# Seven expert tiles a step, new token groups, score maxima over two banks, and 64 by 64 products that turn the attention result

## The edit

Groups are of 4, 4, 3, 3 and 2 chunks (again 99 tiles), seven tile slots make a step, and the first tile of a group may come from slot -2 of its step on. VectorE takes the score maxima of both banks in one instruction, and the subtraction likewise. The attention result is turned by 16 products of 64 x 64 instead of 4 transposes of 128 x 128, so that the output projection is 4 products over all 128 rows instead of 16 over 64. The orders of work within a step are written anew on every engine (TensorE's is shown in part), and the loops after the steps go by tile number.

```diff
-GROUPS = [(0, 4), (4, 8), (8, 12), (12, 15), (15, 16)]
-FIRST_SLOT = -6
-GATHER_AFTER = (1, 2, 2, 2, 2, 2)
+GROUPS = [(0, 4), (4, 8), (8, 11), (11, 14), (14, 16)]
+FIRST_SLOT = -2
+GATHER_AFTER = (1, 1, 1, 1, 1, 2, 2)
...
-SLOTS = 6
+SLOTS = 7
...
             def probs(n, i):
-                act.wait_ge(v_sub, at(n, CB, 2 * i + 2))
-                p2 = pr[:, 2 * i:2 * i + 2, :, :].rearrange("q b g k -> q (b g k)")
+                act.wait_ge(v_sub, at(n, NEXP, i + 1))
+                p2 = pr[:, i, :, :, :].rearrange("q r g k -> q (r g k)")
...
             def o_t(n):
                 act.wait_ge(p_ot, n + 1)
...
-                o = ps[:, M1, :].rearrange("f (i j q) -> f i j q", j=J, q=S)
-                for j in range(J):
-                    last = act.activation(oT[:, :, j, :], o[:, :, j, :], ACT.Identity, bias=bv_s[:, j:j + 1])
-                last.then_inc(a_ot, 1)
+                act.activation(oT[:, :], ps[:, M1, :], ACT.Identity, bias=bv_s[:, 0:1]).then_inc(a_ot, 1)
...
-            def scores(m, u, r):
-
-                s4 = ps[:, SC1 if r else SC0, :].rearrange("q (a k) -> q a k", k=S)
-                dve.wait_ge(p_s, at(m, CB, 2 * u + r + 1))
-                dve.reduce_max(smax[:, r, :], s4, AX.X).then_inc(v_max, 1)
-                dve.wait_ge(v_max, at(m, CB, 2 * u + r + 1))
+            def scores(m, u):
+                s4 = ps[:, SC0:SC1 + 1, :].rearrange("q r (a k) -> q (r a) k", k=S)
+                dve.wait_ge(p_s, at(m, CB, 2 * u + 2))
+                dve.reduce_max(smax[:, :], s4, AX.X).then_inc(v_max, 1)
+                dve.wait_ge(v_max, at(m, NEXP, u + 1))
                 if m:
                     dve.wait_ge(p_pt, at(m - 1, CB, 2 * u + 2))
-                part_of = pr[:, 2 * u:2 * u + 2, 2 * r:2 * r + 2, :].rearrange("q b g (p k) -> q b (g p) k", k=S)
-                dve.tensor_tensor(part_of, s4.rearrange("q (b a) k -> q b a k", b=2),
-                                  bc(smax[:, r, :].rearrange("q (b a) -> q b a", b=2), 3, S),
+                dve.tensor_tensor(pr[:, u, :, :, :].rearrange("q r g (p k) -> q (r g p) k", k=S), s4, bc(smax[:, :], 2, S),
                                   ALU.subtract).then_inc(v_sub, 1)
...
             def o_t(n):
                 pe.wait_ge(v_norm, at(n, 2, 2))
                 if live(n - 1):
-                    pe.wait_ge(v_sh, at(n - 1, SHARED, 2))
-                elif live(n - 2):
-                    pe.wait_ge(v_part, n - 1)
-                for i in range(CT):
-                    last = pe.transpose(ps[:, M1, P * i:P * i + P],
-                                        on[:, 2 * i:2 * i + 2, :].rearrange("q b f -> q (b f)"), ident)
+                    pe.wait_ge(v_part, n)
+                for b in range(CB):
+                    for j in range(J):
+                        rows = slice(S * j, S * j + S)
+                        last = pe.matmul(ps[rows, M1, S * b:S * b + S], on[rows, b, :],
+                                         cst[rows, C_IDENT + S * j:C_IDENT + S * j + S], start=True, stop=True)
                 last.then_inc(p_ot, 1)
 
             def attn_out(n):
                 pe.wait_ge(a_ot, n + 1)
...
                 for i in range(CT):
-                    for j in range(J):
-                        for half in range(2):
-                            last = pe.matmul(ps[S * half:S * half + S, M1, P * i:P * i + P], oT[:, i, j, :],
-                                             wo_s[:, half, j, :], start=(j == 0), stop=(j == J - 1))
+                    last = pe.matmul(ps[:, M1, P * i:P * i + P], oT[:, P * i:P * i + P], wo_s[:, :], start=True, stop=True)
                 last.then_inc(p_ao, 1)
...
             def step(s):
                 c0, c1, c2, c3, q = s, s - 1, s - 2, s - 3, SLOTS * s
+                if q - 3 in TILE_AT:
+                    tile_x(TILE_AT[q - 3], q - 6)
+                if q - 6 in TILE_AT:
+                    tile_down(TILE_AT[q - 6])
+                if q - 5 in TILE_AT:
+                    tile_up(TILE_AT[q - 5], q - 3)
+                if live(c2):
+                    probs_t(c2, 2)
+                if live(c1):
+                    scores(c1, 0)
...
-            tile_rows(LAST_STEP + 1)
-            for q in range(LAST_STEP, LAST_SLOT + 1):
-                if q + 2 in TILE_AT:
-                    tile_rows(q + 2)
-                if q + 1 in TILE_AT:
-                    tile_first(q + 1)
-                tile_second(q)
+            turned, up = TURNED, UP
+            for t in range(DOWN, TILES):
+                while turned < min(t + 3, TILES):
+                    if turned - up >= 2:
+                        tile_first(up)
+                        up += 1
+                    tile_rows(turned)
+                    turned += 1
+                while up < min(t + 2, TILES):
+                    tile_first(up)
+                    up += 1
+                tile_second(t)
```

More of the change, by code:

```diff
@@ L110, in at @@
     return chunk * per_chunk + k
[L113 to L120, removed]
+STEPS = NC + 3
 def live(c):
@@ L130, in done, with bank_x, bank_x2 @@
     return sum(1 for s in TILE_AT if s <= q)
+ROWS_LOADED, WEIGHTS_LOADED, STORED = done(SLOTS * (STEPS - 1) + 5), done(SLOTS * (STEPS - 1) + 6), done(SLOTS * (STEPS - 1) - 1)
+TURNED, UP, DOWN = done(SLOTS * (STEPS - 1) + 3), done(SLOTS * (STEPS - 1) + 1), done(SLOTS * (STEPS - 1))
+COPIED, SIGMOID = done(SLOTS * (STEPS - 1) + 3), done(SLOTS * (STEPS - 1) + 1)
+SUMMED, MULTIPLIED = done(SLOTS * (STEPS - 1)), done(SLOTS * (STEPS - 1) - 1)
+def bank_x(t):
+    return SC0 if t >= TURNED and (t - TURNED) % 2 == 0 else TA
+def bank_x2(t):
+    return SC1 if t >= DOWN and (t - DOWN) % 2 == 0 else TB
 def build(nc, x, ctxT, mask, g_x, g_f, wqT, wkT, wvT, woT, bq, bk, bv, bo, gateT, wcat, sw1T,
@@ L263, in build, with late_chunks @@
         late = [c for k in sorted(COMBINE_AT) if k >= STEPS - 2 for c in COMBINE_AT[k]]
-        def late_chunks(q):
-            return [c for i, c in enumerate(late) if min(LAST_STEP + 1 + 5 * i, LAST_SLOT) == q]
+        def late_chunks(t):
+            return [c for i, c in enumerate(late) if min(SUMMED + 1 + 4 * i, TILES - 1) == t]
         block = ctx.enter_context(nc.Block())
@@ L276, in build @@
             (bo_s[:, :], bo.partition_broadcast(P)), (gate_s[:, :], gateT)]
-        back_loads += [(wo_l[S * h:S * h + S, :, :], woT) for h in range(2)]
-        back_loads += [(bv_s[S * h:S * h + S, :], bv) for h in range(2)]
+        back_loads += [(wo_l[:, :], woT), (bv_s[:, :], bv)]
         shared_loads = [(sw1_s[:, :, :], sw1T), (sw2_s[:, :, :], sw2T), (sw3_s[:, :, :], sw3T)]
@@ L394, in step @@
                         sp.dma_start(dst, src).then_inc(s_shared, 16)
-                if q - 2 in TILE_AT:
-                    rows_load(TILE_AT[q - 2])
-                if q - 1 in TILE_AT:
-                    weights_load(TILE_AT[q - 1])
+                if q - 7 in TILE_AT:
+                    tile_store(TILE_AT[q - 7])
+                if q in TILE_AT:
+                    weights_load(TILE_AT[q])
+                if q - 6 in TILE_AT:
+                    tile_store(TILE_AT[q - 6])
+                if q - 1 in TILE_AT:
+                    rows_load(TILE_AT[q - 1])
+                for c in COMBINE_AT.get(s - 2, []):
+                    store(c)
+                if q + 1 in TILE_AT:
+                    weights_load(TILE_AT[q + 1])
+                if q - 5 in TILE_AT:
+                    tile_store(TILE_AT[q - 5])
+                if q + 2 in TILE_AT:
+                    weights_load(TILE_AT[q + 2])
+                if q in TILE_AT:
+                    rows_load(TILE_AT[q])
+                if q + 1 in TILE_AT:
+                    rows_load(TILE_AT[q + 1])
                 if live(s + 1):
@@ L402, in step @@
                     load_ctx(s)
[L403 to L410, removed]
-                if q + 1 in TILE_AT:
-                    weights_load(TILE_AT[q + 1])
+                if q + 3 in TILE_AT:
+                    weights_load(TILE_AT[q + 3])
+                if q - 4 in TILE_AT:
+                    tile_store(TILE_AT[q - 4])
+                if q + 2 in TILE_AT:
+                    rows_load(TILE_AT[q + 2])
+                if q + 4 in TILE_AT:
+                    weights_load(TILE_AT[q + 4])
+                if q + 3 in TILE_AT:
+                    rows_load(TILE_AT[q + 3])
                 if live(s + 1):
                     load_x(s + 1)
[L415 to L418, removed]
-                if q + 2 in TILE_AT:
[L420 to L434, removed]
                 if q - 3 in TILE_AT:
@@ L437, in step @@
                 if q + 4 in TILE_AT:
-                    weights_load(TILE_AT[q + 4])
+                    rows_load(TILE_AT[q + 4])
                 if q - 2 in TILE_AT:
                     tile_store(TILE_AT[q - 2])
+                if q + 5 in TILE_AT:
+                    weights_load(TILE_AT[q + 5])
+                if q - 1 in TILE_AT:
+                    tile_store(TILE_AT[q - 1])
```

(257 more changed lines are left out.)

234 lines of the change are left out of this document (51 added, 183 removed).

## What the kernel has to compute

```python
x = x + tanh(g_xattn) * attention(layernorm(x), ctx, ctx, mask)   # 16 heads, softmax, then @ wo.T + bo
t = layernorm(x)
score = softmax(t @ gate_w.T); weights, idx = top_k(score, 2)
xs = t[:, None, :] * weights[:, :, None]
for e in range(8):
    h  = silu(xs @ w1[e].T + b1[e])
    x2 = h @ w2[e].T + b2[e]
    x3 = xs @ w3[e].T + b3[e]
    y += sum(x2 * x3 * (idx == e), axis=1)
z = silu(t @ sw1.T) * (t @ sw2.T) @ sw3.T
x = x + tanh(g_ffn) * (y + z)
```

## The kernel as it stood

| | before |
|---|---|
| median of 3 runs | 733.67 us (732.16 to 740.0) |
| profiled execution | 735.14 us, span 733.3 us |
| TensorE busy | 612.5 us, 84% |
| VectorE busy | 477.0 us, 65% |
| ScalarE busy | 449.2 us, 61% |
| GpSimd busy | 397.8 us, 54% |
| chain that ended last | TensorE 66%, VectorE 12%, DMA 6%, ScalarE 5%, issue 5%, GpSimd 4% |

### Profiler output for the unedited kernel

One profiled execution on the slowest core, in us unless ns is written; L12 is line 12 of the kernel. 1 busy time (PEld: TensorE's weight loads), 2 busy tenths in 40 slices (PEclk: granted clock), 3 DMA queues, 4 the chain that ended last, 5 costly groups with the idle time before them and its releaser, 6 DMA issues.

```text
span 733.3 us, 19409 instructions
## 1 busy us (share of the span) xinstructions
PE 612.5 (84%) x6820; PEld 498.0 (68%) x6820; DVE 477.0 (65%) x1355; ACT 449.2 (61%) x808; POOL 397.8 (54%) x449
## 2 busy tenths in 40 slices
PE   1588998998799999989999999899998875776620
PEld 0365776766678887868787878687877653666620
DVE  1345777778766867786767787977775745445441
ACT  2366787877678787867787878677747241333210
POOL 2010264264444545363577676757677776567673
PEclk9998999999999999999999999999999979899875
DMA  3257335154534544444354555454545464899941
GB/s 107 98 208 272 121 120 191 50 172 156 156 102 131 146 136 140 146 105 143 115 157 148 166 151 167 131 148 137 164 146 158 139 165 137 250 306 262 296 133 57
DMA packets 99711, 114.24 MB, mean 156 GB/s; under 512 B 11552, under 2 KB 65440, under 8 KB 99616
## 3 DMA queue, kind: packets, MB, share of 16 engines
q1 hardware_dynamic: 77760, 69.01, 31.9%
q10 hardware_dynamic: 13664, 27.21, 10.7%
q0 software_dynamic: 8192, 16.79, 7.6%
HBM read 68.54 MB, written 44.43 MB: 154 GB/s over the span
## 4 chain that ended last, share of the span: by engine, by line
PE 66%; DVE 12%; DMA 6%; issue 5%; ACT 5%; POOL 4%; SPq 2%; POOLq 0%; ACTq 0%; DVEq 0%
PE ps L1196 7%; PE ps L1118 7%; PE ps L1104 7%; PE ps L1320 4%; PE ps L1143 4%; PE ps L1313 4%; PE ps L1259 4%; DMA xr<-xbin 4%; PE ps L1322 4%; PE ps L1241 4%; PE ps L1249 3%; PE ps L1188 3%; PE ps L1173 2%; PE ps L1271 2%; PE ps L1216 2%
## 5 line engine op out<-in xcount | busy, mean ns | idle before, releaser
L510 POOL DMA_INDIRECT xbin<-xs,idx x128 | 126.8, 990 | 49.7 <-issue 34.1
L983 DVE TENSOR_REDUCE smax<-ps 128x8 f32<-128x512 f32 x128 | 87.4, 683 | 56.2 <-PE ps L1196 56.2
L529 POOL DMA_INDIRECT yg<-ybin,idy x96 | 93.6, 975 | 28.8 <-issue 22.7
L1019 DVE TENSOR_TENSOR x<-ps,wt 128x512 f32<-128x512 f32 x99 | 67.9, 686 | 54.3 <-PE ps L1303 31.9
L616 ACT ACTIVATE prT<-ps 128x512 f32<-128x512 f32 x128 | 76.0, 594 | 32.8 <-PE ps L1104 32.7
L714 ACT ACTIVATE xc<-ps 128x256 f32<-128x256 f32 x99 | 37.8, 383 | 88.0 <-PE ps L1271 45.2
L988 DVE TENSOR_TENSOR pr<-ps,smax 128x512 f32<-128x512 f32 x128 | 88.5, 692 | 4.4
L537 POOL TENSOR_TENSOR yr<-x 128x256 f32<-128x256 f32 x69 | 50.3, 731 | 71.8 <-DVE x L1019 71.0
L468 POOL TENSOR_TENSOR ve<-mv,eps_s 128x4 f32<-128x4 f32 x32 | 6.3, 198 | 152.0 <-DVE mv L856 152.0
L1104 PE MATMUL ps<-cst,pr 128*128 128x128 f32 x512 | 80.6, 280 | 2.4 <-ACT prT L616 2.4
L720 ACT ACTIVATE hb<-ps,wt 128x256 f32<-128x256 f32 x99 | 46.8, 473 | 54.6 <-PE ps L1313 45.1
(11 more groups left out here) (131 smaller groups left out, 1253.4 us busy)
## 6 DMA issues: line engine op xcount, KB each, us to landing
wt<-in_wcat SPq DMA_DIRECT2D x75, 320.5 KB, 3.1
xbin<-zero ACTq DMA_DIRECT2D x8, 2304.0 KB, 12.4
xr<-xbin SPq DMA_DIRECT2D x99, 128.0 KB, 2.7
ybin<-yr SPq DMA_DIRECT2D x99, 128.0 KB, 3.2
wt<-in_wcat ACTq DMA_DIRECT2D x24, 320.5 KB, 4.7
xin<-in_x SPq DMA_DIRECT2D x16, 256.0 KB, 3.9
cT<-in_ctxT SPq DMA_DIRECT2D x16, 256.0 KB
part<-in_x SPq DMA_DIRECT2D x16, 256.0 KB, 3.9
```

The costliest lines, as they stand in the source:

```text
L510: pool.indirect_dma_start(out=xbin[GROUP_OF[r] % 2], out_offset=bass.IndirectOffsetOnAxis(ap=idx[:, r, j // 2, i:i + 1], axis=0), in_=xs[: ...
L529: pool.indirect_dma_start(out=gathered(c)[:, j // 2, i, :], out_offset=None, in_=ybin[GROUP_OF[c]], in_offset=bass.IndirectOffsetOnAxis(ap ...
L983: dve.reduce_max(smax[:, r, :], s4, AX.X).then_inc(v_max, 1)
L1019: dve.tensor_tensor(x32[:, t % 2, :, :, :], ps[:, bank_x2(SLOT_OF[t]), :].rearrange("p (k a d) -> p k a d", k=2, a=TP), b32(t), ALU.add).t ...
```

## Timing with the edit

New time over old: 1.0257, so slower.

The changed kernel takes 755.62 us (median of 4 runs, 753.21 to 760.2) beside 736.84 us for the kernel before on the same chips. The ratio is 1.0257, with a 95% interval of 1.0157 to 1.0357, so the change makes the kernel 2.6% slower. The profiled execution after took 755.29 us, with a span of 753.3 us; before it was 733.3 us. Now and then an execution of a kernel runs over 1.5% longer than its fastest; the times, ratios and intervals given are of the others.

The account below looks back on a forecast made before the run. The prediction took TensorE to bound the middle of the run, and row loads, stores and combines to pace the tail. Its terms, -14 + 10 - 16 + 8 = -12 us, gave 722 us, range 704 to 740 us.

Parts of the forecast that it names:

- full steps are bound by TensorE: Middle of the run: TensorE is the bound, busy 97.06 of 100 us between 300 and 400 us.
- The output projection: Output projection over 16 chunks: 31.5 us at half width, estimated to halve at full width, -16 us.
- turning the result: Turning the attention result: from 11.1 us to about 19.3 us, +8 us.
- Five tiles moved into the steps: Steps: 5 tiles come in from the tail, each at 2.0 us of TensorE, +10 us.
- the sum: Whole run: tail, tiles in steps, output projection and turning add up as -14 + 10 - 16 + 8 = -12 us.
- The way to the other side that was named: Full steps: TensorE waits for ScalarE and VectorE, 97% busy falls to about 92%, end near 745 us; slower had chance 0.21.
- Fewer tail tiles: Tail after the steps: down-projections fall from 29 to 24, 5 x 2.8 = 14 us off.
- GpSimd's gathers: Tail: some 52 gathers, about 65 us, just fit 24 tiles; 16 follow the last store as before, nothing won there.

## Looking back

### Why the prediction was wrong

The forecast was 722 us, 12 us faster; the kernel became 2.6% slower. The main cause is the place of the tile table in VectorE's new order. At each of the five group ends about 5 us of small instructions (5.1 us at the third), which TensorE does not need in that step, stand ahead of a product that it needs next. TensorE waits 20.7 us in all and runs at half clock after the waits (0.50 for 6.8 us at the third group's end). With the table cut into pieces and put behind that product, and all else as it was, the changed kernel took 727.61 us, 1.1% faster than before, instead of 755.62 us. With that product moved behind the table in the kernel before (past a tile's sum and the chunk's row numbers too), that kernel took 775.69 us instead of 736.29 us.

Where the 20.0 us between the two profiled spans lie, read in the three traces at the start of the last chunk's scatter, the start of the last tile's sum, and the start of the last gather's landing (us):

| | before | after | after, table in pieces |
|---|---|---|---|
| last chunk's scatter starts | 609.7 | 635.4 (+25.7) | 610.7 (+1.0) |
| to the last tile's sum | 93.7 | 79.7 (-14.0) | 81.2 (-12.5) |
| to the last gather's landing | 19.5 | 27.9 (+8.4) | 23.6 (+4.1) |
| to the end of the span | 10.4 | 10.4 | 10.4 |

Point by point:

- That full steps are bound by TensorE was right: 36.66 of 36.70 us busy in a step without a group end.
- The products were sized well. The output projection fell by 14.0 us (16 forecast), turning the result rose by 7.3 us (8 forecast). But the 8 us that this leaves are busy time, and not all of it is time: with the products and the two-bank maxima alone put into the kernel before, TensorE was busy for 602.3 us instead of 612.5, the last chunk's scatter came 3.9 us earlier, and the ratio was 0.9963 (0.9924 to 1.0001).
- Five tiles moved into the steps at +10 us, less the 8 us that the products save, made +2 us by the last scatter. With the table in pieces it is +1.0 us; in the changed kernel it is +25.7 us. This is the step that failed: the sum took every step as full and never looked at the five steps in which a group ends. The rows before showed the place: TensorE waited 10.3 us for a shared product, at four of the five group ends, and the step that completes the third group took 39.2 us instead of 35.3.
- That +1.0 us, with the table in pieces, comes so near to the +2 us is partly luck: the first chunk's scatter comes 3.1 us earlier, three steps without tiles take 6.6 us longer, and the rest takes 2.5 us less. The five tiles, with the groups that bring them, cost about 7.1 us in the steps and not 10: so much later does the last scatter come in the changed kernel with the table in pieces than in the same kernel with the old groups, which leave 29 tiles for the tail and not 24.
- The way to the other side that was named, new orders that leave TensorE waiting, is what happened, but not in every step: full steps stayed full, and 300 to 400 us, with one group end in it, is 93.17 us busy.
- Fewer tail tiles were to give 14 us, and between the last scatter and the last tile's sum they gave 14.0 (14.5 between the two groupings with the table in pieces). But GpSimd's gathers were taken to fit the shorter tail, 52 ahead of the last tile's store and 16 behind it as before, with nothing lost. They do not fit: 72 gathers follow the last scatter, 22 of them are left at the last tile's sum, and they take 27.9 us instead of 19.5, so 8.4 of the 14 us are given back. This term stays when the table is cut (4.1 us).
- A smaller cost that the sum did not have: in steps without tiles the new orders wait more. Three such steps took 86.0 us before and 92.6 us after, from one scatter to the third next, with the table in one block or in pieces, and with the old groups too; with the new products and maxima in the old orders they took 84.8 us. The windows of 86 us before and of 92 us after show the same TensorE work in them; which of the waits it is was not followed up (after the length: busy us of TensorE, its weight loads, VectorE, ScalarE and GpSimd, then the granted clock, the DMA share and GB/s):

```profile
94.00:180.00 86.00, 79.88 (x1062) 60.98 (x1058) 64.85 (x204) 69.38 (x114) 40.75 (x46) 1.00 0.38 132
```

```profile
92.00:184.00 92.00, 79.43 (x1065) 60.39 (x1063) 62.73 (x179) 69.47 (x111) 40.02 (x46) 1.00 0.35 123
```

What stays open: how much of the 733 us before belongs to that kernel's own table. The one attempt, its table in pieces, made it 0.8% slower: the load queue then waited 46.3 us for the table instead of 14.2.

### What to carry to other kernels

When an order of work is written anew, look first at the steps that are not like the others. Work that comes once in a few steps (a table, a flush, a new group) goes behind whatever the busiest engine needs next, or in pieces into gaps, but only as far as the engine that reads it lets it move: here the load queue of the changed kernel could wait for it (18.3 us with the table in pieces), and that of the kernel before (46.3 us) could not. And before a saving at the tail is counted, ask which serial work is left after the last tile; a shorter tail only uncovers it.

### What was not expected of the hardware

- A VectorE instruction on a few numbers takes 0.16 to 0.36 us here, and most wait for the one before: 22 of them make the 5.1 us of the table, longer than seven VectorE products of 128 x 512 (0.69 us each).
- A wait of TensorE cost more than its length. It idled 4.08 us until 451.43 us; the granted clock was 0.50 from 449.8 to 456.6 us, and 5.17 us of work ran at it. In the kernel before it idled 2.35 us until 474.71 us, and the window from 474.4 to 477.8 us, with 2.94 us of work, is at 0.50 as well.
- ScalarE switched its function table 50 times after the change and 32 times before, at 1.28 us each, since the new order changes more often between Exp and Silu; its busy time rose from 449.2 to 469.3 us. With the table of tiles in pieces the 50 switches stay (468.6 us busy) and the kernel is still faster than before, so they are not what makes the changed kernel slower.
